# Biases of the first projections as TensorE products, rotation from PSUM, and the first loads on two queues

## The diff under test

- The three broadcast loads of the bias go. One load of the 1536 values into one partition is issued by ScalarE, and TensorE begins each of the five sums with the product of a row of ones and the bias row.
- ScalarE's queue also issues the first two parts of the key weights; SyncE issues the rest.
- VectorE makes the sine and the cosine products, both straight from PSUM; `plain` is gone and GpSimd makes no cosine products.
- ScalarE copies the values from PSUM to `vpad` in place of VectorE's add.
- GpSimd makes the low parts of slices 2 and 3 of the values after its first stack part, in place of one low part of the queries. VectorE makes the other ten.
- Four warm-up products in place of eight; TensorE's order of fills 0 to 3 among the products of the last values is another; ScalarE stacks tile 2 before its first fill copy.

```diff
-        plain = at("plain", 156, [P, 3, E], F32)
+        ones = at("ones", 156, [P, P], F32)
...
-        zeros_set, WARM_UP, KEEP_UP = sem("zeros_set"), 8, 4
-        N_ROPE, N_IDENT, N_LATE, N_FFN = 2, 6, 2, 4
+        zeros_set, ones_set, WARM_UP, KEEP_UP = sem("zeros_set"), sem("ones_set"), 4, 4
+        N_ROPE, N_IDENT, N_LATE, N_FFN = 1, 6, 2, 4
...
-        POOL_K = KC - 1
+        POOL_KS = (2, 3)
+
+        BIAS_PART = (1, 1, 0, 2, 2)
...
-            def bias_part(first, n):
-                return qkvb[first * E:(first + n) * E].partition_broadcast(P)
-
             def load_part(n, k):
                 sp.dma_start(raw[QKV0 + n][:, k], qkv_part(n)[:, k]).then_inc(d_part[n][k], 16)
 
             sp.dma_start(xraw[:, 0:2], xT[:, 0:2]).then_inc(d_x, 16)
-            load_part(0, 0)
-            load_part(0, 1)
             sp.dma_start(xraw[:, 2:], xT[:, 2:]).then_inc(d_x2, 16)
             load_part(0, 2)
             load_part(0, 3)
             sp.dma_start(ropes[:], rope).then_inc(d_rope, 16)
-            sp.dma_start(qkvbs[:, 1], bias_part(1, 1)).then_inc(d_rope, 16)
-            for k in range(KC):
-                load_part(1, k)
-            sp.dma_start(qkvbs[:, 0], bias_part(0, 1)).then_inc(d_bq, 16)
-            for k in range(KC):
-                load_part(2, k)
+            for n in (1, 2):
+                for k in range(KC):
+                    load_part(n, k)
             for dst, src in ((identf[:], ident), (causf[:], causal), (ctxs[:], ctxT), (cols(QN, 1), qn),
                              (cols(KN, 1), kn), (maskx[:], mask)):
                 sp.dma_start(dst, src).then_inc(d_ident, 16)
-            sp.dma_start(qkvbs[:, 2], bias_part(2, 1)).then_inc(d_bv, 16)
...
-            def queries_low_last():
-                part_here(pool, Q_CHUNK, POOL_K)
-                pool.wait_ge(w_hi, KC * Q_CHUNK + POOL_K + 1)
-                minus(low[Q_CHUNK][:, POOL_K], raw[Q_CHUNK][:, POOL_K], high[Q_CHUNK][:, POOL_K]).then_inc(w_lo_last, 1)
-
-
-            def cosine(t):
-                pool.wait_ge(b_done, t + 1)
-                cos = ropes[:, t, 0, :].unsqueeze(1).broadcast_to([P, H, D])
-                nc.gpsimd.tensor_tensor(turned_cos[:, t].rearrange("p (h d) -> p h d", d=D),
-                                        plain[:, t].rearrange("p (h d) -> p h d", d=D), cos, ALU.mult
-                                        ).then_inc(cos_done, 1)
+            def values_low(k):
+                part_here(pool, V_CHUNK, k)
+                pool.wait_ge(w_hi, KC * V_CHUNK + k + 1)
+                minus(low[V_CHUNK][:, k], raw[V_CHUNK][:, k], high[V_CHUNK][:, k]).then_inc(w_lo_pool, 1)
+
 
             def stack_low(t):
                 pool.wait_ge(s_hi, t + 1)
@@ -361,13 +347,9 @@
                 minus(stk[t][:, :, slot * D:(slot + 1) * D], rot[:, t].rearrange("p (h d) -> p h d", d=D),
                       stk[t][:, :, 0:D]).then_inc(s_lo, 1)
 
-            pool.wait_ge(d_rope, 16 * N_ROPE)
-            cosine(0)
-            queries_low_last()
-            cosine(1)
             stack_low(0)
-            cosine(2)
-
+            for k in POOL_KS:
+                values_low(k)
...
+            act.dma_start(qkvbs[0:1].rearrange("p t n -> p (t n)"), qkvb.unsqueeze(0)).then_inc(d_bias, 16)
+            for k in range(2):
+                act.dma_start(raw[QKV0][:, k], wqkv.rearrange("(k p) n -> p k n", p=P)[:, k, E:2 * E]
+                              ).then_inc(d_part[0][k], 16)
+
+            def value_out(c):
+                act.wait_ge(pool_consts, POOL_CONSTS)
+                act.wait_ge(qkv_mm, 4 + c)
+                for s in range(2):
+                    src = ps[:, 3 + c, :].rearrange("p (w s i d) -> p w s i d", s=2, i=4, d=D)[:, :, s]
+                    last = copy(vpad[:, c, :, s, s * D:(s + 1) * D].rearrange("p (w i) d -> p w i d", i=4), src)
+                last.then_inc(v_done, 1)
+
...
             w_high(2)
             stack_high(0)
             stack_high(1)
+            stack_high(2)
             stack_out(0)
-            stack_out(1)
-            stack_high(2)
-            for f in range(2, FILLS):
+            value_out(0)
+            for f in range(1, FILLS):
+                if f == 4:
+                    value_out(1)
                 if f not in BY_DVE:
                     stack_out(f)
...
-            def biased(t):
+            def turned_products(t):
                 dve.wait_ge(qkv_mm, t + 1)
-                if t < 3:
-                    tt(plain[:, t], ps[:, t, :], qkvbs[:, 0 if t == Q_ROWS else 1], ALU.add).then_inc(b_done, 1)
-                else:
-                    c = t - 3
-                    for s in range(2):
-                        part = [a.rearrange("p (w s i d) -> p w s i d", s=2, i=4, d=D)[:, :, s]
-                                for a in (ps[:, t, :], qkvbs[:, 2])]
-                        last = tt(vpad[:, c, :, s, s * D:(s + 1) * D].rearrange("p (w i) d -> p w i d", i=4),
-                                  part[0], part[1], ALU.add)
-                    last.then_inc(b_done, 1)
-
-            def sines(t):
-                dve.wait_ge(b_done, t + 1)
                 for n in range(2):
                     own = slice(n * D // 2, (n + 1) * D // 2)
                     other = slice((1 - n) * D // 2, (2 - n) * D // 2)
                     sin = ropes[:, t, 1, own].unsqueeze(1).broadcast_to([P, H, D // 2])
                     tt(rot[:, t].rearrange("p (h d) -> p h d", d=D)[:, :, own],
-                       plain[:, t].rearrange("p (h d) -> p h d", d=D)[:, :, other], sin, ALU.mult
-                       ).then_inc(sin_done, 1)
+                       heads(ps[:, t, :], H)[:, :, other], sin, ALU.mult).then_inc(sin_done, 1)
+                cos = ropes[:, t, 0, :].unsqueeze(1).broadcast_to([P, H, D])
+                tt(heads(turned_cos[:, t], H), heads(ps[:, t, :], H), cos, ALU.mult).then_inc(cos_done, 1)
 
...
+            nc.vector.memset(ones[0:1], 1.0).then_inc(ones_set, 1)
...
-            biased(0)
-            w_low(Q_CHUNK, range(POOL_K))
-            sines(0)
-            biased(1)
+            w_low(Q_CHUNK, range(3))
+            turned_products(0)
             rotated(0)
-            w_low(2)
-            sines(1)
-            dve.wait_ge(d_bq, 16)
-            biased(2)
+            w_low(Q_CHUNK, (3,))
+            turned_products(1)
             rotated(1)
-            sines(2)
-            dve.wait_ge(pool_consts, POOL_CONSTS)
-            dve.wait_ge(d_bv, 16)
-            biased(3)
+            w_low(V_CHUNK, (0, 1))
+            turned_products(2)
+            rotated(2)
             dve.wait_ge(d_ident, 16 * N_IDENT)
 
             nc.vector.tensor_scalar(cols(QK, 1), cols(QN, 1), cols(KN, 1), XD ** -0.5, ALU.mult, ALU.mult
                                     ).then_inc(dve_consts, 1)
             nc.vector.tensor_copy(causb[:], causf[:, 0:P]).then_inc(dve_consts, 1)
             nc.vector.tensor_scalar(diagb[:], identf[:], MASK_A, None, ALU.mult).then_inc(dve_consts, 1)
-            rotated(2)
-            stack_out(BY_DVE[0])
-            stack_out(BY_DVE[1])
-            biased(4)
-            stack_out(BY_DVE[2])
+            for f in BY_DVE[:-1]:
+                stack_out(f)
...
-                            if (n, k) == (Q_CHUNK, POOL_K):
-                                pe.wait_ge(w_lo_last, 1)
+                            if n == V_CHUNK and k in POOL_KS:
+                                pe.wait_ge(w_lo_pool, k - POOL_KS[0] + 1)
                             else:
-                                pe.wait_ge(w_lo, KC * n + k + 1 - (n > Q_CHUNK))
+                                pe.wait_ge(w_lo, KC * n + k + 1)
                         if t == 0 and i == 2:
                             pe.wait_ge(x_lo, k // 2 + 1)
-                        last = mm(ps[:, t, :], xs[a][:, k, own], (high, low)[b][n][:, k], start=k == i == 0,
+                        last = mm(ps[:, t, :], xs[a][:, k, own], (high, low)[b][n][:, k], start=False,
                                   stop=k == KC - 1 and i == 2)
...
-                    pe.wait_ge(b_done, FILL_BANKS[f] + 1)
+                    pe.wait_ge(rope_done, FILL_BANKS[f] + 1)
...
+            def bias(t):
+                mm(ps[:, t, :], ones[0:1], qkvbs[0:1, BIAS_PART[t]], start=True, stop=False)
+
+            pe.wait_ge(ones_set, 1)
+            pe.wait_ge(d_bias, 16)
             for t in range(3):
-                project(t)
+                bias(t)
+            project(0, (0, 1))
+            bias(3)
+            bias(4)
+            project(0, (2, 3))
+            project(1)
+            project(2)
             project(3)
             pe.wait_ge(d_ident, 16 * N_IDENT)
-            project(4, (0, 1))
             stack_turn(0)
             stack_turn(1)
+            project(4, (0, 1))
+            stack_turn(2)
+            stack_turn(3)
             project(4, (2, 3))
-            for f in range(2, FILLS - 1):
+            for f in range(4, FILLS - 1):
```

(16 more changed lines are left out.)

## What the kernel has to compute

```python
qkv = hidden_states @ qkv_w + qkv_b          # (256x512) @ (512x1536) + 1536
q, k, v = jnp.split(qkv, 3, axis=-1)
...
q = _rope(q, cos, sin)
k = _rope(k, cos, sin)
...
scores = jnp.einsum('bqhd,bkhd->bhqk', q, k) * scale
```

## Baseline

| | before |
|---|---|
| median of 2 runs | 155.78 us (155.66 to 155.9) |
| the profiled execution | 155.86 us, span of its slowest core 154.1 us |
| spans of the eight cores | 152.5 to 154.1 us |
| busy PE / DVE / ACT / POOL | 132.5 / 112.3 / 84.8 / 35.7 us |
| DMA, slices 1 to 6 of 40 | 80, 242, 244, 330, 274, 278 GB/s |
| biases, three loads of 256 KB | 8.7 us from issue to landing |
| weights of the projection, twelve loads of 256 KB | 7.8 us from issue to landing |
| VectorE, one low part at 7.76 us, with GpSimd idle | 0.69 us |
| TensorE, from product to product, at 9.10 us and at 14.83 us | 0.42 and 0.23 us |

### Profiler output for the unedited kernel

The page is one execution under the profiler, slowest core; times in us unless marked ns, Lnnn a source line. Parts: engine busy times, 40 slices in busy tenths (PEclk is TensorE's granted clock), DMA queues, the critical chain, the costliest instruction groups (busy, mean ns, idle before and its releaser), DMA issues.

```text
span 154.1 us, 2496 instructions; the slowest of 8 cores (152.5 to 154.1 us)
## 1 busy us (share of the span) xinstructions
PE 132.5 (86%) x837; PEld 88.8 (58%) x837; DVE 112.3 (73%) x217; ACT 84.8 (55%) x294; POOL 35.7 (23%) x34
## 2 busy tenths in 40 slices
PE   6299958979999999999999799687879999698850
PEld 2067636964344444444533587575678989596740
DVE  0184999957044778766799999999999349937852
ACT  3366270586449868789375344765855777331100
POOL 8002655630004100000000008431431222000901
PEclk9999999999999999999999999999999999999999
DMA  3899979999999999988935999950000000000002
GB/s 80 242 244 330 274 278 356 328 355 325 294 275 307 349 342 312 311 336 274 304 128 168 321 283 306 303 199 0 0 2 0 4 0 2 0 0 0 4 0 68
DMA packets 8940, 29.68 MB, mean 193 GB/s; under 512 B 1888, under 2 KB 3040, under 8 KB 6240
## 3 DMA queue, kind: packets, MB, share of 16 engines
q1 hardware_dynamic: 8784, 29.40, 59.4%
q10 hardware_dynamic: 144, 0.13, 0.3%
HBM read 29.26 MB, written 0.26 MB: 192 GB/s over the span
## 4 chain that ended last, share of the span: by engine, by line
PE 45%; DVE 26%; issue 8%; DMA 7%; SPq 6%; POOL 3%; ACT 3%; POOLq 1%; DVEq 0%
PE ps L912 11%; PE ps L1044 10%; DMA raw<-in_wqkv 7%; DVE low L712 7%; PE ps L957 5%; PE ps L1175 5%; SPq L278 4%; PE ps L1121 4%; PE ps L1030 3%; DVE high L707 3%; DVE xprob L797 3%; PE ps L1061 2%; PE ps L1002 2%; PE ps L1004 2%; DVE low L597 2%
## 5 line engine op out<-in xcount | busy, mean ns | idle before, releaser
L335 POOL TENSOR_TENSOR small<-small 128x4 f32<-128x4 f32 (+1 forms) x12 | 16.9, 1411 | 96.2 <-DVE small L789 65.8
L1121 PE MATMUL ps<-high,x1T 128*128 128x512 f32 x64 | 23.4, 409 | 1.1 <-DVE low L712 0.7
L712 DVE TENSOR_TENSOR low<-raw,high 128x2048 fp32r<-128x2048 f32 x8 | 18.3, 2288 | 0.2
L931 PE MATMUL ps<-high,xs 128*128 128x512 f32 x40 | 15.0, 452 | 2.9 <-ACT high L406 2.9
L1044 PE MATMUL ps<-raw,vTx 128*64 128x512 f32 x64 | 17.0, 616 | 0.0
L459 ACT ACTIVATE prob<-ps,small 128x256 f32<-128x256 f32 x32 | 14.7, 481 | 1.3 <-DVE small L668 1.3
L1121 PEld LDWEIGHTS ps<-high,x1T 128*128 128x128 f32 x64 | 12.0, 188 | 3.8 <-issue 1.7
L675 DVE COPY probT<-ps 128x512 f32<-128x512 f32 x8 | 5.5, 690 | 11.8 <-PE ps L912 11.8
L406 ACT ACTIVATE high<-raw 128x512 fp32r<-128x512 f32 (+1 forms) x13 | 9.5, 729 | 7.7 <-DMA raw<-in_wqkv 7.6
L1175 PE MATMUL ps<-vw,xprobT 128*128 128x256 f32 x96 | 13.2, 289 | 0.0
L406 ACT ACTIVATE vw<-ps 128x512 fp32r<-128x512 f32 x16 | 9.6, 608 | 6.2 <-PE ps L1044 6.2
(11 more groups left out here) (142 smaller groups left out, 258.0 us busy)
## 6 DMA issues: line engine op xcount, KB each, us to landing
raw<-in_woT SPq DMA_DIRECT2D x8, 1024.0 KB, 15.5
raw<-in_wqT SPq DMA_DIRECT2D x8, 1024.0 KB, 7.6
raw<-in_wqkv SPq DMA_DIRECT2D x12, 256.0 KB, 7.8
raw<-in_wvT SPq DMA_DIRECT2D x2, 1024.0 KB, 13.5
raw<-in_wkT SPq DMA_DIRECT2D x2, 1024.0 KB, 18.0
raw<-in_wout SPq DMA_DIRECT2D x1, 1024.0 KB, 12.8
raw<-in_baseT SPq DMA_DIRECT2D x1, 1024.0 KB, 9.5
qkvbs<-in_qkvb SPq DMA_DIRECT2D x3, 256.0 KB, 8.7
```

What stands on the lines that cost most here:

```text
L335: return nc.gpsimd.tensor_tensor(dst, src, cols(MHALF, n), ALU.pow)
L712: tt(low[s][:], raw[s][:], high[g % HI_SLOTS][:].bitcast(F32), ALU.subtract).then_inc(wq_lo, 1)
L931: last = mm(ps[:, t, :], xs[a][:, k, own], (high, low)[b][n][:, k], start=k == i == 0, stop=k == KC - 1 and i == 2)
L1121: last = mm(ps[:, g % 2, :], x1T[a][:, k], w[:, k], start=first and n == 0, stop=final and n == len(ks) * len(passes) - 1)
```

## On the chip

Run time went up by 2.0%.

| | before | after |
|---|---|---|
| median | 156.02 us (10 runs) | 159.12 us (11 runs) |
| ratio | | 1.0199, 95% interval 1.0173 to 1.0226 |
| spans of the eight cores, profiled execution | 152.5 to 154.1 us | 153.3 to 157.4 us |
| first scores on the slowest core | 34.43 us | 37.76 us |
| busy PE / DVE / ACT / POOL | 132.5 / 112.3 / 84.8 / 35.7 us | 141.4 / 107.3 / 85.9 / 32.4 us |

The kernel is 3.1 us slower, and the first scores start 3.3 us later, so the loss is made ahead of them. VectorE and GpSimd have less to do, as intended. TensorE has 8.9 us more. A bias product is the product of the row of ones and a bias row in float32.

What follows compares the result with a forecast made beforehand. The chain from the projection weights' load to the first scores was taken as the bound. Weights 1.9 us sooner, mostly given back by GpSimd, net 0 to 0.8, likeliest 0.6 with the second queue: 155.2 us, range 153.7 to 156.5.

Steps and rivals of the forecast that it cites:

- the bias products hide in waits: On TensorE, the bias products, with ScalarE's value copies, were to fall into waits; no time was put on them.
- The named way to end slower: TensorE before the first scores, idle in gaps and half warmed up, takes 0.42 us per product, not 0.23: about 158.9 us.
- the first scores decide the end: TensorE works nearly without pause from first scores at 34.5 us until 74 us, so their shift reaches the end whole.
- The chain of the forecast: Before the first scores: landing 19.2, high part 0.63, stack copy 1.04, GpSimd stack 1.51, two low parts: 25.0 to 25.9 us.
- The landing of the weights: Last projection weight part, without two 256 KB bias broadcasts ahead of it, lands 1.9 us sooner, at 19.2 us.
- VectorE's relief: VectorE loses bias adds, value adds and a low part, gains three cosine products: about 2.5 us less, mostly off the path.
- The second queue: Starting the first loads on two queues may give some 0.3 us more.
- The low parts on GpSimd: Last two value low parts, behind GpSimd's first stack, keep TensorE waiting: up to 1.74 us each, about 1.3 undisturbed.

## Review

### Why the prediction of 155.2 us was wrong

The forecast was 155.2 us, a little faster, in a range of 153.7 to 156.5. Measured were 159.12 us against 156.02, ratio 1.0199 (1.0173 to 1.0226): slower.

**The main cause: two of the five float32 bias products lie in the middle of the first projection and held TensorE for 3.7 us there, and with it every engine that waits for the first sum.** Without the five products the kernel took 156.39 us, ratio to the kernel before 0.9986; with products of the same kind added to the kernel before, and nothing else but fewer warm-up products, 161.19 us, ratio 1.0276; with each product in float32r, one record in place of two, 156.56 us, ratio 0.9976. That it is the two in the middle rests on less: with these moved behind the third sum, four cores with a clock near 0.98 in one execution had spans of 151.9 to 154.5 us, where the changed kernel had 156.1 to 157.4.

- **The step that failed** was the sentence that the bias products hide in waits: a term put at nothing, without a price. At the lower of TensorE's two levels, 1.2 GHz, each took 1.7 to 1.9 us, so the three ahead of the projection filled 3.2 to 8.6 us and ended about when the first weights were ready, which was nearly free. The two in the middle, the pair, then ran from 12.57 to 16.3 us, when the operands of the products behind it were at hand. The price could be read before: in the kernel before, the output projection's four float32 products of 512 columns show as eight records, and two of them make 0.86 us in the chain at the upper level, 2.4 GHz; the bias products took twice that at the lower.

```profile
74.44 0.86 PE ps L1061 x2
...
L1061 PE MATMUL ps<-raw,attT x8: 592/592/697, 74.3 to 81.5; 128*128 128x512 f32 x8
```

- The Trainium skill, FP8 and Floating Point Precision, section TensorE Precision Notes, has it as "True FP32: 4 passes through PE array". The traces agree: 1.7 us and more for 512 columns is four times the 0.42 us that a float32r product takes at the lower level.
- **The lower level made it twice as dear.** On the slowest core TensorE was busy all of 12 to 16 us, the granted clock was reported as 1.00, and yet products came 0.42 us apart until 19.5 us. On the two cores that ran the pair wholly at the upper level, it took 1.98 and 1.99 us and the span was 153.3 and 153.6 us, against 156.1 to 157.4 us on the others. With float32 products of zeros over all 128 partitions in place of one, the upper level was there by 8.2 to 10.7 us on all cores, and the kernel took 157.53 us, ratio 1.0036.
- The Trainium skill, TensorE: Matmul & The Clock Gate, Part 1, says that "the default state is throttled, and activity releases the throttle", by how busy the array has been. The busy share in the profile did not tell it here: 4.00 of 4 us busy, nearly all with one-partition rows, and no rise. The measurement decides.
- **The named way to end slower** was that TensorE, idle in gaps and warmed up half as long, does this stretch at 0.42 us per product, for 158.9 us. It had the right size and half the mechanism. A stretch at 0.42 us per product it was, but the bias products made most of it. Without them, and with the four warm-up products kept, the loss was gone. The first fast record (0.4 us) came at 11.68 to 16.58 us on the eight cores then, at 10.33 to 15.46 us before the change and at 13.82 to 21.44 us after it; before the change four cores had also had a first fast stretch at 6 to 8 us, which ended again. That the shorter warm-up has a small part is not excluded; it was not changed alone.
- **That the first scores decide the end** was right: they moved by 3.3 us and the median by 3.1.
- **The chain of the forecast** went from the landing of the last weights through the last high part straight to the first stack copy on ScalarE. It did not hold either: that copy waited 3.45 us for the rotated tile, which waited for the first sum on TensorE. It began at 21.43 us, where the forecast's terms put it at 19.8. From there the two low parts on GpSimd and VectorE ended at 27.3 and 27.9 us, where 25.0 to 25.9 was forecast.
- **The landing of the weights** was put 1.9 us sooner and was 3.8 us sooner (ScalarE took the last part at 17.35 us in place of 21.12, slowest cores). It did not count, as TensorE was behind.
- **VectorE's relief** was put at about 2.5 us and mostly off the path. It was busy 5.0 us less (107.3 in place of 112.3 us) and that gave nothing back, as TensorE set the path.
- **The second queue** was to give 0.3 us. It cost: with it the first two parts were ready at 7.64 and 9.95 us, on one queue at 6.43 and 7.40. With the first loads back on one queue the kernel took 158.82 us, ratio 1.0127 (1.0078 to 1.0176), against 159.12 us and 1.0199: between a tenth and a third of the loss by these figures, and not clearly apart from none.
- **The low parts on GpSimd** took 3.43 us for two, as forecast at up to 1.74 each. But TensorE waited 1.10 and 0.73 us for VectorE's two instead, which ran beside them in 3.47 us where 0.69 us each is the price alone. In the run without bias products this wait was 1.92 and 0.72 us on the slowest core, and its granted clock then was 0.57 for 4 us. That is where the sooner weights were lost there, as far as the trace shows; no run took these waits away.

### What to carry to other kernels

Moving an add from VectorE to TensorE as a rank-one product is not free because it has one row: in float32 a pair of such products of 512 columns took 1.98 us with one row and 1.88 us with 128 at the upper level, 3.78 us at the lower, and 1.21 us there in float32r. Count the records that one product of that type leaves in the trace, price it at the level of TensorE that its neighbours show, and put it where TensorE waits, not between products whose operands are ready. Read the pace from the distance of equal products on every core, since the slowest core is the metric.

### What was not expected of the hardware

- The level of TensorE differs from core to core in one execution of one program: after the change the first short projection record (0.4 us) came at 13.82 us on one core and at 21.44 us on another.
- One-partition products kept TensorE busy without a rise: 4.00 of 4 us busy and still 0.42 us per product behind them, where the same number of float32 products over 128 partitions had the upper level by 8.2 to 10.7 us on all cores.
- The granted clock of the profile was 1.00 over stretches in which 512 columns took 0.42 us, so it does not show the lower level at the start of these kernels; after an idle stretch it did (0.57).
- Taking away two broadcast loads of 256 KB brought the last weights 3.8 us sooner. From 8 to 12 us the eight cores moved 200 to 278 GB/s before, 304 to 323 after, and 307 to 350 with the first weights back on one queue, so this is not the queue's doing. Whether the broadcasts' form slows the transfers was not tried by itself.
